# A fourth span in the last list of tiles: the seventh eighth of the tokens fetched and mixed before the last scatter

**Trace summary.** How to read it: one execution, slowest core, us unless ns; L and a number is a source line. 1 busy time by engine, 2 the same in 40 slices (tenths; PEclk the granted TensorE clock), 3 DMA queues, 4 the chain that set the end, 5 groups by cost and what they waited for, 6 DMA issues and landing times.

```text
span 501.2 us, 15780 instructions
## 1 busy us (share of the span) xinstructions
PE 434.7 (87%) x5267; PEld 341.1 (68%) x5267; DVE 365.3 (73%) x1040; ACT 343.5 (69%) x1513; POOL 337.9 (67%) x490
## 2 busy tenths in 40 slices
PE   6898888988888888888889996979888989898985
PEld 5565666666666666666654443978888888887985
DVE  6767999999999999999956755545666434334776
ACT  3676999999999999999966552533544556446750
POOL 6985855554678677886743888666667666666560
PEclk9999999999999999999989998789999899999999
DMA  8461000000000130030060122133332222218436
GB/s 222 119 184 48 13 12 12 13 12 14 13 13 13 18 114 12 12 93 14 9 195 7 48 66 83 54 101 91 105 89 76 73 79 72 74 54 255 146 97 184
DMA packets 61514, 36.48 MB, mean 73 GB/s; under 512 B 25806, under 2 KB 57334, under 8 KB 61306
## 3 DMA queue, kind: packets, MB, share of 16 engines
q1 hardware_dynamic: 54682, 25.24, 19.6%
q0 software_dynamic: 4352, 9.45, 5.6%
q10 hardware_dynamic: 2400, 0.79, 0.6%
HBM read 20.56 MB, written 14.88 MB: 71 GB/s over the span
## 4 chain that ended last, share of the span: by engine, by line
PE 40%; ACT 22%; DVE 16%; issue 14%; POOL 3%; DMA 1%; another core or an unknown queue 1%; DVEq 0%; SPq 0%; ACTq 0%; POOLq 0%
ACT pr L1034 22%; PE pAm L2022 13%; DVE nmax L1101 8%; PE pSpm L2030 7%; PE pScm L2030 7%; PE pAm L1506 4%; DVE oT L947 2%; PE pm L767 1%; PE pV L761 1%; POOL y_scr L1689 1%; PE pScm L1521 1%; PE pQ L754 1%; PE pSpm L1513 1%; DVE stat L1358 1%; POOL hn L351 1%
## 5 line engine op out<-in xcount | busy, mean ns | idle before, releaser
L1034 ACT ACTIVATE pr<-pS,nmax 128x136 f32<-128x136 f32 x512 | 185.0, 380 | 13.5 <-DVE nmax L1101 13.3
L1771 ACT ACTIVATE act<-pAm,w1t 128x128 f32<-128x128 f32 x288 | 80.5, 380 | 83.5 <-remote 64.3
L1034 ACT ACTIVATION_READ_ACCUMULATOR pr<-pS,nmax 128x1 f32 x512 | 108.7, 212 | 0.0
L1689 POOL DMA_INDIRECT y_scr<-ys,si x72 | 75.2, 1045 | 37.2 <-issue 16.2
L1063 PE MATMUL pS<-kT,qbd 64*128 64x136 f32 x1024 | 93.8, 302 | 1.5 <-ACT pr L1034 1.2
L1101 DVE TENSOR_REDUCE nmax<-pS 128x4 f32<-128x544 f32 x128 | 87.6, 684 | 2.1 <-PE pS L1067 1.4
L1109 DVE STREAM_TRANSPOSE prT<-pr 128x640 f32<-128x640 f32 x96 | 81.1, 845 | 8.7 <-ACT pr L1034 0.2
L2022 PE MATMUL pAm<-hgT,w1t 128*128 128x128 f32 x576 | 80.8, 285 | 5.6 <-DVE w1t L1880 2.7
L1654 POOL DMA_INDIRECT xs<-h_all,pos_i x64 | 64.7, 1011 | 26.3 <-issue 10.6
L2022 PEld LDWEIGHTS pAm<-hgT,w1t 128*128 128x128 f32 x576 | 74.0, 201 | 7.7 <-issue 3.9
L1063 PEld LDWEIGHTS pS<-kT,qbd 64*128 64x128 f32 x1024 | 68.3, 186 | 14.6 <-ACT pr L1034 1.1
(11 more groups left out here) (293 smaller groups left out, 682.2 us busy)
## 6 DMA issues: line engine op xcount, KB each, us to landing
hg<-xs SPq DMA_DIRECT2D x72, 72.0 KB
vbd<-v_scr SPq DMA_DIRECT2D x132, 16.0 KB, 1.8
v_scr<-h_all SPq DMA_DIRECT2D x8, 256.0 KB, 2.4
h_all<-y_scr SPq DMA_DIRECT2D x8, 256.0 KB
x_all<-in_L_attn_x SPq DMA_DIRECT2D x3, 512.0 KB, 6.4
w_all<-in_L_ffn_W SPq DMA_DIRECT2D x2, 768.0 KB, 5.1
w_all<-in_L_ffn_W SPq DMA_DIRECT2D x3, 512.0 KB, 5.5
y_scr<-ys,si POOLq DMA_INDIRECT x72
```

The lines of the kernel that those rows point to most:

```text
L1034: e.activation(pr[:, n, to:to + SPAN], scored(j, gi)[:, lo:lo + SPAN], ACT.Exp, bias=nmax[:, k:k + 1], scale=-1.0, accum_out=rs[u][:, k:k ...
L1689: e.indirect_dma_start(out=y_scr, out_offset=bass.IndirectOffsetOnAxis(ap=si[:, j:j + 1].bitcast(U32), axis=0), in_=ys[j % R // 2][:, j % ...
L1771: e.activation(ac(u)[:, k, :], pU[u % W][:, k, :], ACT.Relu, bias=w1t[u // 2 % 4][:, u % 2, FF + D + k:FF + D + k + 1]).then_inc(a_up.sem, 1)
```

**Starting point.**

- timed runs: 504.75 us median, 501.91 to 505.66
- the profiled execution: 502.97 us, span of the core 501.2 us
- mean granted TensorE clock: 0.975 of full
- PE busy: 434.7 us, 87% of the span
- DVE, ACT, POOL busy: 365.3, 343.5, 337.9 us
- DMA: 36.48 MB, mean 73 GB/s

**Reference program.**

```python
score = relu(xf @ rw1 + rb1) @ rw2 + rb2          # router, 8 experts
_, topi = top_k(score, 2)
gate = softmax(where(mask, score, -inf))
for e in range(8):
    y = relu(xf @ W1[e] + b1[e]) @ W2[e] + b2[e]
    out = out + gate[:, e:e+1] * y
x = x + gb * out
```

**Patch.** The last list gets four spans. The third span now ends where the first seven eighths of the tokens are done (tile 64), and a fourth holds the rest. For that `ranked` also counts the rows up to the seventh eighth, `place` keeps that count in `run7`, and `listed(3)` works with four groups of eight instead of three. SP fetches chunks 12 and 13 behind `landed(N0 + 2 * NE)`, after two of the first half's stores; only chunks 14 and 15 stay behind `landed(NF)`. PE mixes chunks 12 and 13 where the ten unread products stood.

```diff
-            HALF, LAST = NT // 2 // TC, 3 * NT // 4 // TC
+            HALF, LAST, EIGHTH = NT // 2 // TC, 3 * NT // 4 // TC, 7 * NT // 8 // TC
...
                 noted(e.tensor_tensor(posg[:, 0:n, :], pPre_of(p)[:, 0:n, :], per_expert(before, n), ALU.add))
+                if p == len(PARTS) - 1:
+                    noted(e.tensor_tensor(run7[:, :], pPre_of(p)[:, n + 1, :], before, ALU.add))
                 kept(e)
                 noted(e.tensor_tensor(run[:, :], pPre_of(p)[:, n, :], before, ALU.add))
...
                 for m in range(n):
-                    mm = e.matmul(pPre_of(p)[:, m + 1:n + 1, :], onesb[:, :], strided(ohb[p][:, m, :], 0, [[0, n - m], [1, NE]]),
+                    to = n + 2 if p == len(PARTS) - 1 and m < n // 2 else n + 1
+                    mm = e.matmul(pPre_of(p)[:, m + 1:to, :], onesb[:, :], strided(ohb[p][:, m, :], 0, [[0, to - m - 1], [1, NE]]),
...
                 for c in range(HALF, LAST):
                     fetch(e, c)
-                for c in range(HALF):
+                for c in range(2):
+                    store(e, c)
+                landed(e, N0 + 2 * NE)
+                for c in range(LAST, EIGHTH):
+                    fetch(e, c)
+                for c in range(2, HALF):
                     store(e, c)
                 landed(e, NF)
-                for c in range(LAST, NCH):
+                for c in range(EIGHTH, NCH):
                     fetch(e, c)
...
-                    tiles_, n = hi - lo, max(1, k) * NE
+                    tiles_, n = hi - lo, (1, 1, 2, 4)[k] * NE
+                    kinds = 3 if k == 3 else 2
...
+                        if k == 3:
+                            noted(e.scalar_tensor_tensor(out=cnt[:, 2, :], in0=run7[:, :], scalar=float(FT - 1), in1=basec[:, :], op0=ALU.add, op1=ALU.subtract))
...
-                        if k == 1 or k == 2:
-                            noted(e.tensor_copy(begun[k - 1][:, :], cnt_i[:, 1, :]))
+                        if k >= 1:
+                            noted(e.tensor_copy(begun[k - 1][:, :], cnt_i[:, kinds - 1, :]))
...
-                            noted(e.tensor_tensor(tcu[0][:, 4 * NE:], til[:, 1, :], begun[1][:, :], ALU.subtract))
+                            noted(e.tensor_tensor(tcu[0][:, 4 * NE:5 * NE], begun[2][:, :], begun[1][:, :], ALU.subtract))
+                            noted(e.tensor_tensor(tcu[0][:, 5 * NE:], til[:, 1, :], begun[2][:, :], ALU.subtract))
+                            noted(e.scalar_tensor_tensor(out=begin[:, 3 * NE:4 * NE], in0=begun[2][:, :], scalar=float(FT), in1=basec[:, :], op0=ALU.mult, op1=ALU.add))
...
                         if k == 3:
-                            noted(e.tensor_scalar(over[:, 0:tiles_], seg[:, 0:tiles_], float(2 * NE), -float(NE), ALU.is_ge, ALU.mult))
-                            kept(e)
-                            noted(e.tensor_tensor(past[:, 0:tiles_], past[:, 0:tiles_], over[:, 0:tiles_], ALU.add))
+                            for past_ in (2, 3):
+                                noted(e.tensor_scalar(over[:, 0:tiles_], seg[:, 0:tiles_], float(past_ * NE), -float(NE), ALU.is_ge, ALU.mult))
+                                kept(e)
+                                noted(e.tensor_tensor(past[:, 0:tiles_], past[:, 0:tiles_], over[:, 0:tiles_], ALU.add))
+                                kept(e)
...
                 e.wait_ge(v_y.sem, (NF // 2) + RP)
-                idle_products(e, 10)
+                for c in range(LAST, EIGHTH):
+                    mixed(e, c)
                 landed(e, NF)
                 idle_products(e, 12)
-                for c in range(LAST, NCH):
+                for c in range(EIGHTH, NCH):
                     mixed(e, c)
```

More of the change, by code:

```diff
@@ L1164, in build @@
             padt = sm("padt", [P, NE + SPARE, XR])
[L1165 to L1168, removed]
+            cnt = sm("cnt", [P, 3, NE])
+            cnt_i = sm("cnt_i", [P, 3, NE], I32)
+            til = sm("til", [P, 3, NE])
+            begun = [sm(f"begun{k}", [P, NE]) for k in range(3)]
+            run7 = sm("run7", [P, NE])
             used = sm("used", [P, NE])
@@ L1172, in build @@
             most = sm("most", [P, NE])
[L1173 to L1178, removed]
+            begin = sm("begin", [P, 4 * NE + 1])
+            off = sm("off", [P, 4 * NE + 1])
+            step_of = sm("step_of", [P, 4 * NE])
+            tcu = [sm(f"tcu{k}", [P, 6 * NE]) for k in range(2)]
+            ge = sm("ge", [P, NB, 4 * NE])
+            gew = sm("gew", [P, NB, 4 * NE])
             rof = sm("rof", [P, NB])
@@ L1301, in pPre_of @@
                 bank = pX if p < len(PARTS) - 1 else pSc
-                place_of = bank[:, 0, P:P + (TPB + 1) * NE]
+                place_of = bank[:, 0, P:P + (TPB + 2) * NE]
                 return place_of.rearrange("p (t k) -> p t k", k=NE)
@@ L1810, in listed @@
                         noted(e.tensor_scalar(cnt[:, 1, :], cnt[:, 0, :], float(FT - 1), None, ALU.add))
+                        if k == 3:
+                            noted(e.scalar_tensor_tensor(out=cnt[:, 2, :], in0=run7[:, :], scalar=float(FT - 1), in1=basec[:, :], op0=ALU.add, op1=ALU.subtract))
                         kept(e)
-                        noted(e.tensor_copy(cnt_i[:, :, :], cnt[:, :, :]))
+                        noted(e.tensor_copy(cnt_i[:, 0:kinds, :], cnt[:, 0:kinds, :]))
                         kept(e)
-                        noted(e.tensor_scalar(cnt_i[:, :, :], cnt_i[:, :, :], FT.bit_length() - 1, None, ALU.logical_shift_right))
+                        noted(e.tensor_scalar(cnt_i[:, 0:kinds, :], cnt_i[:, 0:kinds, :], FT.bit_length() - 1, None, ALU.logical_shift_right))
                         kept(e)
-                        noted(e.tensor_copy(til[:, :, :], cnt_i[:, :, :]))
-                        if k == 1 or k == 2:
-                            noted(e.tensor_copy(begun[k - 1][:, :], cnt_i[:, 1, :]))
+                        noted(e.tensor_copy(til[:, 0:kinds, :], cnt_i[:, 0:kinds, :]))
+                        if k >= 1:
+                            noted(e.tensor_copy(begun[k - 1][:, :], cnt_i[:, kinds - 1, :]))
                     if part == 1:
```

**Predicted.** The end was taken as bound by the transfer of the last two of four fetches, with DVE close behind. The end's -1.6 us plus 0.1 at tile 9 gave -1.5, 503.25 against 504.75 us; range 500.4 to 506.2.

**Effect.** The kernel now needs 0.5% less time.

The changed kernel took **501.77 us** (median of 20 runs, 499.63 to 504.23), the kernel before 503.7 (20 runs, 501.91 to 507.78). The ratio is 0.995, with a 95% interval of 0.9935 to 0.9966: 0.5% faster. Two more sets, on two chips, gave 0.9961 (0.9938 to 0.9984) and 0.9944 (0.9918 to 0.997). The forecast was 503.25 against 504.75, a gain of 1.5 us; the medians of the three sets moved by 1.9, 2.5 and 2.8 us.

The account below looks back on a forecast made before the run.

Parts of the forecast that it names:

- The fetches: SP's tail: chunks 12 and 13 fetched early from about 477.6, there by 483 ahead of PE, at no cost.
- PE's clock: PE's last 40 passes: 1.2 GHz for 3.3 us, then full clock; DVE ends at 497.15, 1.6 us earlier.
- rival 1: Program's end: clock back early or never falling, DVE the bound; gain 2.0 us, 502.75 us; chance 0.22.
- This is the most that can be won.: DVE's last eight operations, without waits from 493.85, end at 496.7 against 498.76: at most 2.1 us earlier.
- The sum: Whole kernel: -1.6 at the end plus 0.1 at tile 9, -1.5 us, giving 503.25 against 504.75.
- The term of the end: From the last scatter to DVE's last addition: 1.6 us earlier, with PE's clock low for part of it.
- Place at tile 9: PE waits there for DVE's `pos`; the added `run7` operation makes it 0.1 us later.
- The lists: DVE, tiles 16 to 26: 2.4 us of added work, covered by pauses at tiles 20, 22 and 24; cost zero.
- What was to prove it wrong: Last scatter starting at another time than 487.4, or DVE's chunk 11 end moving, would mean something ahead of the end changed.
- The slower rival: Program's end: PE stays at 1.2 GHz through its 40 passes; 1.0 us later, 505.75 us; chance 0.12.

Follow-up runs that it names:

- the first two profiles: Two profiled executions of the changed kernel, nothing edited between them: 12.5 and 12.3 us from the last scatter's start to the end of the span.
- the third profile: Another profiled execution of the unedited changed kernel, in a set with ratio 0.9944 to the kernel before: 11.2 us from the last scatter's start to the span's end.
- the two such profiles with the clock kept up: Changed kernel plus ten unread products ahead of the last scatter's wait, one also with eight behind the last tile: 9.2 us from last scatter to DVE's end.
- the lists alone: The changed kernel's ranking and four-span lists, with SP's and PE's queues at the end as before: ratios 0.9987 and 1.0014 to the kernel before.
- the kernel without the unread products: The changed kernel without the twelve unread products behind the last scatter's landing: 502.29 us, ratio 0.9971 to the kernel before.
- two comparisons of medians: Changed kernel against itself with ten unread products ahead of the wait (0.1 us), and with eight more behind the last tile (0.5 us).
- the additions: Changed kernel with eight and ten added unread products, and chunks 8 to 11's additions moved from DVE to POOL: 502.19 us, ratio 1.0046 to the kernel before.
- the small fill: The changed kernel with one small fill of unread memory on POOL behind its last scatter: 505.47 us, ratio 1.001 to the kernel before.

**Why the prediction was right, and where its size was off.**

The sign, the place and the range were right (501.77 lies in 500.4 to 506.2, and the change is within 1%). Of the 1.5 us between 503.25 and 501.77, 1.05 is the kernel before, whose median was 504.75 of three runs and 503.7 of twenty. The 1% taken as the least that can be told from no change was too coarse: here twenty runs of each told 0.5% from none. Step by step:

- **The fetches.** Right. The early two went out 9.7 us ahead of the last scatter (9.8 forecast), in time for PE. The four landed in 2.9 to 3.2 us; 3.1 was taken, from 2.6 to 5.0.
- **PE's clock.** Right in mechanism and, in the first two profiles, in place: 0.50 under the unread products, 24 passes in 4.4 and 4.5 us. The low stretch of the first profile lasted about 3.4 us, where 3.3 was carried over from the kernel before, but it began some 1.2 us behind the first unread product and not with it. The first profile's end came 1.3 us earlier, 1.6 was forecast for it. In the third profile rival 1 happened.
- **"This is the most that can be won."** This step failed. The bound of 2.1 us was put from the last scatter, by DVE's start on chunk 12 at 493.85, 6.5 us behind it. The third profile gained 2.6 (11.4 to 8.75). DVE's start hangs on its last result, not on the last scatter. These are the last result in the kernel before, then in the first profile of the changed kernel; then the last result, the last scatter and DVE's scalings in the third:

```profile
484.84 0.42 DVE L1896 TENSOR_TENSOR ys<-pScm,w1t 128x256 f32<-128x256 f32 x1 [1.56 <-remote]
```

```profile
482.88 0.42 DVE L1912 TENSOR_TENSOR ys<-pScm,w1t 128x256 f32<-128x256 f32 x1 [1.58 <-remote]
```

```profile
484.20 0.42 DVE L1912 TENSOR_TENSOR ys<-pScm,w1t 128x256 f32<-128x256 f32 x1
...
487.57 1.07 POOL L1698 DMA_INDIRECT y_scr<-ys,si  x1 [0.30 <-issue]
...
493.23 0.75 DVE L1281 TENSOR_TENSOR w_all<-pAm,modbc 128x256 f32<-128x256 f32 x2
...
495.23 0.42 DVE L1281 TENSOR_TENSOR w_all<-pAm,modbc 128x256 f32<-128x256 f32 x1 [0.15 <-PE pAm L1271]
```

From the start of that result to the scaling of chunk 12 it is 9.0 us in the kernel before (484.84 to 493.85) and in the changed kernel (482.88 to 491.87; 484.20 to 493.23). The last scatter starts 2.5 us behind that result in some executions and up to 3.6 in others; in the third profile it is 3.4, so DVE is ahead by another 0.8 us. Where the distance was 2.5 as in the kernel before, the bound held: the two such profiles with the clock kept up gave 9.2 to DVE's end, 2.2 us less than 11.4. Why the distance differs is open. The range took its edge from the scatter of runs, and so held.

- **The sum.** The term of the end, 1.6 us, came out too small in the mean. The ends of the three profiles of the changed kernel give 10.03, 9.83 and 8.75 to DVE's last addition. The two of the kernel before give 11.38 in the mean, so the three gained 1.35, 1.55 and 2.63 us, 1.8 in the mean. With the two profiles of the lists alone (11.5 and 12.0) counted to the old end it is 2.0. The medians give 1.9 to 2.8; what they give beyond the profiles stays open.
- **Place at tile 9.** From the start of `posg` to PE's next product it took 0.99 us before (343.89 to 344.88) and 1.06 in the changed kernel (343.07 to 344.13): 0.07, where 0.1 was forecast, in one profile of each.
- **The lists.** No cost that can be measured, as forecast; the two sets of the lists alone show it. Each of the four long operations grew to 1.22 us, by 0.27 and not 0.32. But the pauses didn't shrink as forecast. In the changed kernel's first profile the pause before DVE's result is gone at tile 20 (0.85 before), 1.71 us at tile 22 (0.91) and 0.43 at tile 24 (1.31). So the cover at each tile, on which the forecast rested, isn't shown. DVE at the three tiles:

```profile
373.43 0.42 DVE L1912 TENSOR_TENSOR ys<-pSpm,w1t 128x256 f32<-128x256 f32 x1
...
379.44 0.42 DVE L1912 TENSOR_TENSOR ys<-pScm,w1t 128x256 f32<-128x256 f32 x1 [1.71 <-remote]
...
381.73 1.22 DVE L1865 TENSOR_REDUCE rof<-gew 128x32 f32<-128x1024 f32 x1
...
384.09 0.42 DVE L1912 TENSOR_TENSOR ys<-pSpm,w1t 128x256 f32<-128x256 f32 x1 [0.43 <-issue]
```

- **What was to prove it wrong.** "If the last scatter starts at another time than 487.4, or if the end of DVE's chunk 11 moves" was a bad test. Both moved by 2.0 us, and yet the runs of the lists alone found nothing changed ahead of the end: the last scatter's time scatters by more than the whole effect (484.11 and 487.39 in the two profiles of the kernel before, which come from two chips; and the spans of the changed kernel's first twenty runs reach from 497.9 to 502.5). Distances from it were the right thing to compare.
- **The slower rival** (PE at 1.2 GHz through its 40 passes) was seen in no profile. The nearest to it is the kernel without the unread products: with its last 8 products, 16 passes of mixing, at the low clock, DVE's end was still 1.1 us earlier than before.

Whether the clock costs the changed kernel's median something is not settled: holding it is worth 0.6 to 0.8 us to DVE's end in profiles that met the low clock under the unread products, and 0.1 and 0.5 us in two comparisons of medians.

**What to carry to other kernels.**

When executions scatter by more than the effect, put the bound and the comparison on distances within one execution, and find out for each engine which event its start really hangs on: a bound measured from the wrong event is not a bound. Work that waits only for a part of the last stage can be cut out of the tail by sorting the stage, if the sorting itself is cheap; here its cost couldn't be measured. Before the tail is shortened further, look at every engine's last instruction, not just at the one that computes last.

**What the runs showed of the hardware.**

- POOL's closing drain ended 8.5 to 8.6 us behind the end of POOL's last operation in all thirteen profiles, whatever that operation was: scatters in the kernel before (488.53 to 497.15) and in the changed one (486.57 to 495.1), the additions (491.52 to 500.2), the small fill (495.59 to 504.2). In the last two the program ended 0.1 to 0.2 us behind the drain. In the others there was slack between the drain and the end: 4.0 us in the kernel before, 2.8 in the first profile of the changed kernel, 1.6 in the third.
- A POOL addition slowed DVE's products beside it. Two of DVE's products with the gates took 0.60 us alone, and beside a POOL addition 1.11 and twice 1.08. DVE's two scalings of chunks 12 and 13, which read PSUM (`pAm`), took 0.75 us beside POOL's last addition, as they do without it. This is the timeline of the kernel with POOL's additions:

```profile
485.25 0.60 DVE L1253 SCALAR_TENSOR_TENSOR padt<-padt,gates 128x128 f32<-128x128 f32 x2
...
486.23 1.11 DVE L1253 SCALAR_TENSOR_TENSOR padt<-padt,gates 128x128 f32<-128x128 f32 x2
486.45 0.73 POOL L1287 TENSOR_TENSOR padt<-padt,x_all 128x256 f32<-128x256 f32 x1
...
490.63 0.75 DVE L1282 TENSOR_TENSOR w_all<-pAm,modbc 128x256 f32<-128x256 f32 x2
490.79 0.73 POOL L1287 TENSOR_TENSOR padt<-padt,x_all 128x256 f32<-128x256 f32 x1 [0.69 <-DVE padt L1259]
```

The Trainium skill, page "SBUF — State Buffer", section "SBUF: two separate sides", says that a DVE operation with two SBUF inputs and a GpSimd operation that reads SBUF lock each other out for a whole instruction. The 0.5 us more agree with that.
